# The product with V of four attention units: one block in one turn, or two pieces in two turns

**Profile.** The page is one execution under the profiler, slowest core; times in us unless marked ns, Lnnn a source line. Parts: engine busy times, 40 slices in busy tenths (PEclk is TensorE's granted clock), DMA queues, the critical chain, the costliest instruction groups (busy, mean ns, idle before and its releaser), DMA issues.

```text
span 4665.8 us, 109353 instructions
## 1 busy us (share of the span) xinstructions
PE 4594.3 (98%) x43520; PEld 3789.0 (81%) x43520; DVE 3356.9 (72%) x6581; ACT 2841.0 (61%) x5861; POOL 2636.8 (57%) x2566
## 2 busy tenths in 40 slices
PE   7999999999999999999999999999999999999998
PEld 5888888888888888888888888887788877888787
DVE  6859577595875958769497684966859668596784
ACT  6739367393773837648386483855838558294682
POOL 6548284472844729447294572935639366393652
PEclk9999999999999999999999999999999999999999
DMA  5132041320413204132041321313213041230410
GB/s 162 55 91 88 10 140 47 95 83 10 146 42 100 79 19 141 38 104 84 26 126 37 110 78 40 116 33 116 72 48 112 28 121 67 53 112 24 125 54 10
DMA packets 199980, 354.44 MB, mean 76 GB/s; under 512 B 26417, under 2 KB 127537, under 8 KB 199473
## 3 DMA queue, kind: packets, MB, share of 16 engines
q1 hardware_dynamic: 199472, 347.45, 23.7%
HBM read 104.08 MB, written 16.78 MB: 26 GB/s over the span
## 4 chain that ended last, share of the span: by engine, by line
PE 93%; DVE 2%; ACT 1%; SPq 1%; issue 1%; DMA 1%; POOL 0%; DVEq 0%; ACTq 0%; POOLq 0%
PE psum L1291 20%; PE psum L1268 11%; PE psum L1227 10%; PE psum L1164 10%; PE psum L1165 10%; PE psum L1166 10%; PE psum L1330 5%; PE psum L1184 5%; PE psum L1236 2%; PE psum L1191 2%; PE psum L1213 2%; PE psum L1354 2%; PE psum L1172 1%; PE psum L1371 1%; PE psum L1276 1%
## 5 line engine op out<-in xcount | busy, mean ns | idle before, releaser
L946 DVE CUSTOM_DVE_ANT_0 row<-psum,row,we_neg 128x1024 f32<-128x1024 f32 x1024 | 1304.6, 1275 | 61.6 <-PE psum L1227 31.7
L723 ACT ACTIVATE row<-row,neg_max 128x1024 f32<-128x1024 f32 x1024 | 1173.7, 1146 | 21.1 <-DVE neg_max L946 20.8
L1291 PE MATMUL psum<-ident,row 128*128 128x128 f32 x8192 | 1092.3, 277 | 18.2 <-ACT row L723 17.9
L1291 PEld LDWEIGHTS psum<-ident,row 128*128 128x128 f32 x8192 | 911.3, 141 | 208.2 <-issue 95.2
L588 POOL COPY row<-adj_sided 128x1024 f32 x784 | 797.7, 1043 | 151.0 <-PE psum L1291 142.8
L967 DVE COPY pT<-psum 128x512 f32<-128x512 f32 x1024 | 703.7, 687 | 114.3 <-PE psum L1291 113.0
L1227 PE MATMUL psum<-ks,qs 96*128 96x512 f32 x2048 | 733.4, 439 | 19.5 <-DMA qs<-q_lo 18.1
L738 ACT ACTIVATE pT<-psum 128x512 f32<-128x512 f32 x1024 | 600.3, 586 | 134.2 <-PE psum L1291 134.0
L1164 PE MATMUL psum<-z_lo,adjT_hi 128*128 128x256 f32 x2048 | 596.3, 291 | 0.0
L1165 PE MATMUL psum<-z_hi,adjT_hi 128*128 128x256 f32 x2048 | 579.3, 283 | 0.0
L1166 PE MATMUL psum<-z_hi,adjT_lo 128*128 128x256 f32 x2048 | 579.3, 283 | 0.0
(11 more groups left out here) (142 smaller groups left out, 8239.1 us busy)
## 6 DMA issues: line engine op xcount, KB each, us to landing
row<-adj_sided SPq DMA_DIRECT2D x240, 512.0 KB, 3.0
adj_n<-in_adj_dram SPq DMA_DIRECT2D x64, 1024.0 KB, 6.9
x<-in_x_dram SPq DMA_DIRECT2D x32, 1024.0 KB, 6.1
ks<-k_hi SPq DMA_DIRECT2D x256, 128.0 KB, 3.1
qs<-q_hi SPq DMA_DIRECT2D x512, 64.0 KB, 2.5
ks<-k_lo SPq DMA_DIRECT2D x128, 128.0 KB, 2.7
qs<-q_lo SPq DMA_DIRECT2D x256, 64.0 KB, 2.1
out_dram<-y_out SPq DMA_DIRECT2D x32, 512.0 KB, 4.5
```

What stands on the lines that cost most here:

```text
L723: nc.scalar.activation(row[:, u % ROW_SLOTS, :], row[:, u % ROW_SLOTS, :], ACT.Exp, scale=-1.0, bias=neg_max[:, u:u + 1], accum_out=row_su ...
L946: nc.vector.tensor_tensor_reduce(row[:, n % ROW_SLOTS, :], score_pair(n), row[:, n % ROW_SLOTS, :], we_neg[:, n % H:n % H + 1], 3e38, ALU. ...
L1291: last = nc.tensor.transpose(pT_bank(k)[:, i * P:(i + 1) * P], row[:, u % ROW_SLOTS, j * P:(j + 1) * P], ident)
```

**Old kernel.**

| | before |
|---|---|
| time, median of 3 runs | 4669.17 us |
| profiled execution: time, span | 4667.59 us, 4665.8 us |
| granted TensorE clock | 0.996 |
| busy: PE, DVE, ACT, POOL | 98%, 72%, 61%, 57% |
| PE in the chain that ended last | 93% |
| DVE bias and row minimum, L946 | 1275 ns each, x1024 |
| ACT exponential, L723 | 1146 ns each, x1024 |
| DVE move of a transposed half, L967 | 687 ns each, x1024 |
| ACT move of a transposed half, L738 | 586 ns each, x1024 |
| PE product with V, L1268 | 553.4 us busy, x16384 |
| PEld idle before L1268, until issue | 180.5 us |

**Task.**

```python
q = (h @ W_q.T).reshape(b, n, H, HD).transpose(0, 2, 1, 3)
k = (h @ W_k.T).reshape(b, n, H, HD).transpose(0, 2, 1, 3)
v = (h @ W_v.T).reshape(b, n, H, HD).transpose(0, 2, 1, 3)
scores = jnp.einsum('bhid,bhjd->bhij', q, k) / math.sqrt(HD) + edge_bias
scores = jnp.where(adj_mask[:, None], scores, -jnp.inf)
attn = jax.nn.softmax(scores, axis=-1)
out = jnp.einsum('bhij,bhjd->bhid', attn, v)
...
return out @ W_o.T
```

**Change tried.** The list of pieces has one entry instead of two. All eight blocks of a group, for its four units, run in turn 7 + 4g, followed there by the product with the reciprocals. `OUT_LAG` and `TURNS`, which are computed from the number of pieces, fall by one: the copy of the reciprocals and the multiplication that ends the group move one turn ahead, and the loop has one turn fewer per batch.

```diff
     PT_SLOTS = 6
-    AV_STEPS = ((0, 4), (4, 8))
+    AV_STEPS = ((0, 8),)
     EARLY_ADJ = 2
     EARLY_ROWS = 3
     LAG = 2
     AV_LAG = LAG + G + 1
     OUT_LAG = AV_LAG + len(AV_STEPS)
     TURNS = AV_LAG + UNITS - G + len(AV_STEPS)
```

**After the run.** Run time went up by 0.68%.

The kernel takes 4701.82 us after the change (median of 4 runs, 4700.21 to 4702.25) against 4669.41 us before (median of 4), a ratio of 1.0068 with a 95% interval of 1.0056 to 1.0080: 32.4 us slower.

The account below looks back on a forecast made before the run. TensorE was taken to set the pace at 7.90 us a group, its saving becoming a wait (period 8.00): 208 groups lose 21 us, 48 save 12 us, net about 8 us slower, 4677 us, range 4640 to 4700.

Parts of the forecast that it names:

- TensorE would save about 0.26 us a group: Attention stage: joining the two V-product pieces frees about 0.26 us of TensorE per group, 67 us over 256 groups.
- the saving would turn into a wait for an exponential: Middle groups: TensorE waits for ScalarE's exponential, so the period becomes 7.90 to 8.00 us, likeliest 8.00.
- The size of the chain: Series from scores through VectorE's move, minimum pass and exponential to next scores: 7.89 us, against 7.64 for TensorE alone.
- the forecast's 208 groups: About 13 of the 16 groups of each batch, held by the wait, losing 0.10 us each, 21 us.
- The groups at the edges: Some 48 groups at the edges of the attention stage, not held, saving 0.26 us each, 12 us.
- the chain might overlap enough to vanish: Rival: chain instructions overlap, the wait vanishes, all 67 us come through, about 4602 us; faster by over 0.2% had chance 0.30.

Follow-up runs that it names:

- the later transposes: All transposes one turn later behind their scores (LAG 3, not 2): 4723.18 us on the kernel after the change, 4710.69 us on the two-piece kernel before.

**Why the prediction was right and where it was wrong.**

A group is four turns of the attention stage, 256 groups in all; before, TensorE took 7.90 us for one. A turn makes the scores of one unit and transposes eight blocks of an earlier one, of which ScalarE moves the first four (the even half) and VectorE the last four (the odd half).

**That TensorE would save about 0.26 us a group: right.** The turns with the V product took 3.60 us after the change, against 3.88 us for the same work in two pieces. With VectorE's minimum pass and ScalarE's exponential cut to half a row, so that in the middle of a batch nothing else holds TensorE, one block gave 7.61 us a group and two pieces 7.90, and the kernels took 4592.71 and 4652.25 us.

**That the saving would turn into a wait for an exponential: right, and this is the main cause.** The kernel became 32.4 us slower because TensorE, having saved 0.28 us a group, came to wait for an exponential that the block itself makes late. The block of 64 matrix instructions stands ahead of its turn's transposes, so VectorE gets the odd half of them 3.95 us after that turn's scores began; before it was 3.07. The next scores come behind the block as well, so VectorE's next minimum pass is late either way (the odd half, which alone the forecast named, holds it 0.09 us longer than the scores would), the exponential behind the pass is late too, and the transposes of two turns later need that exponential. TensorE's weight loads for those transposes stood idle 0.61 us in each middle group. The turn took 1.79 us where a plain one takes 1.34: 0.45 lost against 0.28 saved, 0.17 net, and a group went from 7.90 to 8.07 us. In the whole run the weight loads of the transposes waited 187.0 us for exponentials, 289 times.

Shown are the saving, and that it comes through once the minimum passes and exponentials are half as long; the cut shortened both, in every turn, so no run separates them. The order of the links is read from the trace, and no run parts the late odd half from the late scores. The earlier copy and multiplication at the end of a group are cleared: put back to their old turn, they left the kernel at 4702.7 us, and the exponential waited 0.16 us for VectorE's minimum with nothing else in front of it on ScalarE.

**The size of the chain: wrong, and it is the step that failed.** The forecast added 3.97 (scores to odd move) + 0.69 (move) + 1.28 (minimum pass) + 1.15 (exponential) + 0.8 (transposes to next scores) = 7.89 us and took 8.00 with handoffs. Measured from start to start the links were 3.95 + 0.61 + 1.31 + 1.30 + 0.90 = 8.07. The first three terms came out 0.07 shorter. The exponential to the first transpose was 0.15 longer than the exponential itself, and transposes that start after a wait took 0.90 to the next scores where running ones take 0.79. So the middle groups lost 0.17 us each, not 0.10; over the forecast's 208 groups that makes about 15 us, the larger part of its miss.

On the link from the transposes to VectorE's move, "Perfetto Trace Analysis" of the Trainium skill, on the tensor engine instruction, says that the profiler computes a matmul's end instead of observing it, and that the semaphore goes out only when PSUM has acknowledged. By that rule a reader of PSUM starts after the end shown, and the trace agrees: transposes that began at 2421.24 are shown for 1.09 us, to 2422.33, and VectorE's move of their last half starts at 2422.44, 0.11 us later.

**The groups at the edges: wrong.** About 48 groups at the ends of the stage were to save 0.26 us each, 12 us. No such gain came. In the ninth batch the first block starts 16.59 us after the first scores in both kernels, and from the block of the fifteenth group to the product with `w_ns` it took 19.21 us after the change and 19.11 before. Two groups in between gained, from 8.98 to 8.84 us (there VectorE had waited 1.43 us for a row from GpSimd) and from 8.18 to 8.08; the other twelve went from 7.90 to between 8.05 and 8.07. The 14 periods took 111.94 us before and 113.66 after. Over all 16 batches these periods took 1786.0 us before and 1817.8 after, 31.8 us more, and the two ends of the stage together 1.6 us more, where the forecast had 12 us less. Without the 12 us, and with 0.17 instead of 0.10, the forecast's own sum (208 groups) would have been 4669 + 35 = 4704 us, against 4701.82 measured.

**That the chain might overlap enough to vanish, for 4602 us: it did not.** 4592.71 us came only with half of the two passes left out, and that is partly the cut's own doing: the two-piece kernel with it took 4652.25 us.

**What to carry to other kernels.**

A change that saves time on the engine that sets the pace, and puts its work into one long stretch, is to be priced by what stands behind the stretch in order: follow one full round from start to start, over every engine that works in order, and compare its length with the pace engine's own time. Where another engine has little slack, the growth of its idle time lengthens the period: here VectorE, busy 7.56 of 7.90 us, idled 0.34 us a group before and 0.51 after, and the period grew by the same 0.17. And one dependence moved away from the round, as with the later transposes, isn't enough while the next one hangs on the same late instruction.

**What the runs showed that was not expected.**

- Going over from scores to the 32-column V product and back costs TensorE 0.28 to 0.29 us per visit beyond its instructions (3.88 against 3.60 us of turns, 7.90 against 7.61 us of period).
- Transposes that start after a wait reach the next scores in 0.90 us, running ones in 0.79 (2407.31 to 2408.10 in the kernel before). In the waiting turn they start 0.89 us after its scores, in a plain turn 0.55, so a start that is late by 0.34 us lengthened the turn by 0.45.
- The transposes placed ahead of the block made the kernel 156 us slower than the kernel before (4825.99 us against 4670.19) with the same instructions: a long block may be covering a wait of the work behind it.
